# Cross attention as one stream of 208 key tiles: a score tile beside the weighted sum of the tile 17 places back

**Profiler page.** How to read it: one execution, slowest core, us unless ns; L and a number is a source line. 1 busy time by engine, 2 the same in 40 slices (tenths; PEclk the granted TensorE clock), 3 DMA queues, 4 the chain that set the end, 5 groups by cost and what they waited for, 6 DMA issues and landing times. The chain is left out here.

```text
span 1701.2 us, 22665 instructions
## 1 busy us (share of the span) xinstructions
PE 1497.4 (88%) x6882; PEld 1171.7 (69%) x6882; DVE 1134.6 (67%) x1445; ACT 740.2 (44%) x1256; POOL 623.3 (37%) x461
## 2 busy tenths in 40 slices
PE   5999778998999899989998998799989998987548
PEld 4878556776877687768776876587768776766233
DVE  5533784389539943994399447965995499474876
ACT  3422453255325532553355333532553255374555
POOL 3310441066107600850085007521751187251520
PEclk9999888999999999999999999899999998999768
DMA  5751222134313431343044314343344325687000
GB/s 171 221 146 47 75 90 56 35 103 133 105 41 109 127 106 39 109 135 106 31 123 125 102 38 126 109 136 103 109 133 142 96 78 177 216 313 165 3 1 25
DMA packets 112934, 182.96 MB, mean 108 GB/s; under 512 B 11448, under 2 KB 44728, under 8 KB 112848
## 3 DMA queue, kind: packets, MB, share of 16 engines
q1 hardware_dynamic: 104272, 158.44, 29.5%
q0 software_dynamic: 8576, 23.60, 4.9%
HBM read 147.92 MB, written 36.70 MB: 109 GB/s over the span
## 5 line engine op out<-in xcount | busy, mean ns | idle before, releaser
L100 PE MATMUL psum<-p_hi,nat_hi 128*128 128x512 f32 (+1 forms) x832 | 344.9, 415 | 67.3 <-DVE nat_lo L624 38.5
L624 POOL TENSOR_TENSOR nat_lo<-nat_raw,nat_hi 128x512 fp32r<-128x512 f32 x96 | 148.4, 1546 | 593.0 <-ACT nat_hi L564 592.2
L100 PE MATMUL psum<-aq_hi,ct_hi 128*128 128x512 f32 (+1 forms) x832 | 337.2, 405 | 24.6 <-DVE ct_lo L582 24.6
L664 POOL TENSOR_TENSOR acc<-scores,acc 128x512 f32<-128x512 f32 (+1 forms) x176 | 315.2, 1791 | 112.8 <-ACT scores L543 106.7
L102 PE MATMUL psum<-p_hi,nat_lo 128*128 128x512 f32 (+1 forms) x832 | 333.2, 400 | 0.0
L101 PE MATMUL psum<-p_lo,nat_hi 128*128 128x512 f32 (+1 forms) x832 | 333.0, 400 | 0.0
L102 PE MATMUL psum<-aq_hi,ct_lo 128*128 128x512 f32 (+1 forms) x832 | 327.9, 394 | 0.0
L101 PE MATMUL psum<-aq_lo,ct_hi 128*128 128x512 f32 (+1 forms) x832 | 326.8, 393 | 0.0
L531 ACT ACTIVATE scores<-psum 128x512 f32<-128x512 f32 (+1 forms) x208 | 124.2, 597 | 422.4 <-PE psum L102 422.4
L100 PEld LDWEIGHTS psum<-p_hi,nat_hi 128*128 128x128 f32 (+1 forms) x832 | 160.9, 193 | 127.1 <-DVE nat_lo L624 36.7
L617 DVE TENSOR_TENSOR p_lo<-scores,p_hi 128x512 fp32r<-128x512 f32 (+1 forms) x208 | 226.0, 1089 | 24.7 <-ACT p_hi L550 24.7
(11 more groups left out here) (222 smaller groups left out, 1694.2 us busy)
## 6 DMA issues: line engine op xcount, KB each, us to landing
nat_raw<-in_ctx SPq DMA_DIRECT2D x192, 256.0 KB, 3.1
rawt<-in_ctx SPq DMA_DIRECT2D x96, 256.0 KB, 3.5
ctx_sums<-ostage POOLq DMA_DIRECT2D x16, 1024.0 KB, 6.8
aq_raw<-in_L_ffn_w SPq DMA_DIRECT2D x64, 256.0 KB, 3.4
scores<-ctx_sums SPq DMA_DIRECT2D x32, 512.0 KB, 6.7
absorbed_q<-stage SPq DMA_DIRECT2D x32, 448.0 KB, 4.3
aq_raw<-absorbed_q SPq DMA_DIRECT2D x56, 256.0 KB, 3.1
w_quantised<-w_out POOLq DMA_DIRECT2D x32, 128.0 KB, 3.7
```

The lines of the kernel that those rows point to most:

```text
L100: mm(out, wh, xh, start=first, stop=False)
L624: dve.tensor_tensor(nat_lo[0:r, s, :], nat_raw[0:r, s, :], nat_hi[0:r, s, :], ALU.subtract).then_inc(s_nlo[k % 2], 1)
L664: pool.tensor_tensor(acc[0:r, half, :], scores[0:r, half, k, :], before, ALU.add).then_inc(s_sum, 1)
```

**Timings so far.**

| what | before |
|---|---|
| median of 3 runs | 1709.02 us (1707.48 to 1710.52) |
| span of the profiled execution | 1701.2 us |
| TensorE (PE) busy | 1497.4 us (88%), 6882 matmuls |
| VectorE (DVE) busy | 1134.6 us (67%) |
| ScalarE (ACT) busy | 740.2 us (44%) |
| GpSimd (POOL) busy | 623.3 us (37%) |
| mean granted TensorE clock | 0.952 |
| DMA | 182.96 MB, 108 GB/s |

**Reference program.**

```python
def _L0_xattn_ref(x, context, ln_gamma, ln_beta, w_q, w_kv, w_out, b_out, gate):
    xn = _layernorm(x, ln_gamma, ln_beta)                 # x: 8 x 64 x 512
    q = (xn @ w_q).reshape(B, SQ, NUM_HEADS, DIM_HEAD)    # 16 heads of 64
    kv = context @ w_kv                                   # context: 8 x 1601 x 512
    k, v = jnp.split(kv, 2, axis=-1)
    ...
    scores = jnp.einsum('bqhd,bkhd->bhqk', q * SCALE, k)
    attn = jax.nn.softmax(scores, axis=-1)
    out = jnp.einsum('bhqk,bkhd->bqhd', attn, v).reshape(B, SQ, INNER)
    out = out @ w_out + b_out
    return out * jnp.tanh(gate[0])

x = x + _L0_xattn_ref(_layernorm(x, axis=-1), ctx_1024, ...)
x = x + _L0_attn_ref(_layernorm(x, axis=-1), ...)   # causal self attention in bfloat16, 64 long
x = x + _L0_ffn_ref(_layernorm(x, axis=-1), ...)    # 512 -> 2048 -> 512, weights quantised per tensor
```

**Patch.** The three stages and the loops are gone. The 208 tiles (8 batches, 2 halves, 13 tiles) are numbered through, and all engines walk the same unrolled slots: in slot g TensorE computes the scores of tile g + 17, and then the weighted sum of tile g. The transposed context of a batch is kept for both halves (13 tiles of `ct_hi` and `ct_lo`, where there were 2), while `scores` shrinks from 26 to 17 tiles, `p` from 13 to 3, `nat` from 4 to 3, and score banks from 3 to 2. One bank serves all transposes of maxima and sums, one that of the context. VectorE takes all `nat_lo` splits; GpSimd only sums the exponentials. The stores of sums and quantised weights move from GpSimd's queue to SyncE's. Absorbed queries and weights come in pieces of one tile at fixed slots. At the end of the stream the first three pieces of the sums are split ahead of the last unit's scaling, and the value weights one chunk every two slots.

```diff
+LEAD = 4
+AHEAD = KT + LEAD
+TILES = UNITS * KT
+SCORES = KT + LEAD
+PTILES = 3
+NATS = 3
...
+                ("ct_hi", [P, KT, C, P], F32R), ("ct_lo", [P, KT, C, P], F32R),
+                ("scores", [P, SCORES, HALF], F32),
+                ("p_hi", [P, PTILES, HALF], F32R), ("p_lo", [P, PTILES, HALF], F32R),
+                ("nat_hi", [P, NATS, D], F32R), ("nat_lo", [P, NATS, D], F32R),
...
+    def pe_slot(pe, g):
+        n = g + AHEAD
+        if exists(n):
+            t_scores(pe, n)
+        if turned(n + 2):
+            t_tr(pe, ctx_tile(n + 2))
+        if n % KT == 0 and 0 < n <= TILES:
+            t_max_rows(pe, n // KT - 1)
+        if g >= 0 and g % KT == KT - 1:
+            t_den_rows(pe, g // KT)
+        if g >= 0:
+            t_pv(pe, g)
+        if n % KT == 0 and 0 < n <= TILES:
+            t_max_cols(pe, n // KT - 1)
+        if g >= 0 and g % KT == KT - 1:
+            t_den_cols(pe, g // KT)
+
+    def act_slot(act, g):
+        n = g + AHEAD
+        if n % KT == 1 and KT < n <= TILES + 1:
+            a_max(act, n // KT - 1)
+        if g > 0 and g % KT == 0:
+            a_rec(act, g // KT - 1)
+        if exists(g + 2):
+            a_exp(act, g + 2)
+        if exists(g + 1):
+            a_phi(act, g + 1)
+        if exists(g + 2):
+            a_nat(act, g + 2)
+        if piece_at(n) and piece_at(n)[1] < 4:
+            a_aq(act, *piece_at(n))
+        if exists(n):
+            a_scores(act, n)
+        if turned(n + 2):
+            a_ct(act, ctx_tile(n + 2))
+
+    def dve_slot(dve, g):
+        n = g + AHEAD
+        if g > 0 and g % KT == 0:
+            v_out(dve, g // KT - 1)
+        if exists(g + 2):
+            v_sub(dve, g + 2)
+        if exists(g + 1):
+            v_plo(dve, g + 1)
+        if exists(g + 2):
+            v_nat(dve, g + 2)
+        if piece_at(n):
+            v, i = piece_at(n)
+            if i < 4:
+                v_aq(dve, v, i)
+            elif v < UNITS // 2:
+                v_w_max(dve, v, i)
+            else:
+                v_w_quantise(dve, v, i)
...
+        if n % KT == 0 and 0 < n <= TILES:
+            v_mcol(dve, n // KT - 1)
+        if exists(n) and n % KT:
+            v_max(dve, n)
+        if turned(n + 2):
+            v_ct(dve, ctx_tile(n + 2))
+        if g >= 0 and g % KT == KT - 1:
+            v_den(dve, g // KT)
...
         @block.gpsimd
         def _(pool):
...
+            for n in range(TILES):
+                if n % KT:
+                    g_sum(pool, n)
...
         @block.tensor
         def _(pe):
...
+            for m in range(2):
+                t_tr(pe, m)
+            for g in SLOTS:
+                pe_slot(pe, g)
             cross_pe(pe)
```

More of the change, by code:

```diff
@@ L59, in kr, with where, ctx_tile, piece_number @@
     return min(P, SK - k * P)
[L62 to L81, removed]
+def where(n):
+    return n // KT // 2, n // KT % 2, n % KT
+def ctx_tile(n):
+    b, _, k = where(n)
+    return b * KT + k
+def piece_number(v, i):
+    return i - 4 if v == 0 else 4 + 8 * (v - 1) + (i if v < UNITS - 1 else i - 4)
 class Chain:
@@ L230, in prologue @@
     RING = 4
-    (w_raw, wq_hi, wq_lo, wk_hi, wk_lo, xt_hi, xt_lo, x), _ = mem.run(mem.offset["scores"], (
+    (w_raw, wq_hi, wq_lo, wk_hi, wk_lo, xt_hi, xt_lo, x, q_hi, q_lo, wk_raw, gamma, beta), end = mem.run(mem.offset["ct_hi"], (
         ("wq_raw", [P, C, INNER], F32), ("wq_hi", [P, C, INNER], F32R), ("wq_lo", [P, C, INNER], F32R),
         ("wk_hi", [P, J, D], F32R), ("wk_lo", [P, J, D], F32R),
[L234 to L241, removed]
+        ("xt_hi", [P, C, ROWS], F32R), ("xt_lo", [P, C, ROWS], F32R), ("x_pro", [P, RT, D], F32),
+        ("q_pad_hi", [P, 2, 2, ROWS], F32R), ("q_pad_lo", [P, 2, 2, ROWS], F32R),
+        ("wk_raw", [P, C, INNER], F32), ("gamma", [P, D], F32), ("beta", [P, D], F32)))
+    stage = mem.put("stage", [P, RING, NB, 2, SQ], F32, at=max(end, mem.next))
+    ident, ident_bf, mv, std, rawt = (M[n] for n in ("ident", "ident_bf", "mv", "std", "rawt"))
     s_x, s_g, s_b, s_w = M["s_x"], sem("gamma_loaded"), sem("beta_loaded"), sem("wq_then_wk_loaded")
@@ L509, in load_aq, with load_rawt @@
[L509 to L519, removed]
+    MISC, TURN = 3, 2
+    def load_rawt(sp, m):
+        b, k = m // KT, m % KT
+        sp.wait_ge(s_tr, m - RAWT + 1)
+        sp.dma_start(rawt[0:kr(k), m % RAWT, :], ctx_dram[b, k * P:k * P + kr(k), :]).then_inc(s_rawt[m % RAWT], 16)
@@ new lines, in load_nat, with w_piece @@
+    def load_nat(sp, n):
+        b, _, k = where(n)
+        if n >= NATS:
+            sp.wait_ge(s_nlo, n - NATS + 1)
+        sp.dma_start(nat_raw[0:kr(k), n % NATS, :], ctx_dram[b, k * P:k * P + kr(k), :]).then_inc(s_nat[n % NATS], 16)
+    w_rows = [A["L0_ffn_w1"].rearrange("(c p) d -> c p d", p=P), A["L0_ffn_w2"].rearrange("(c p) n -> c p n", p=P)]
+    def w_piece(v, i):
+        n = 4 * (v % (UNITS // 2)) + i - 4
+        return (0, n, 0) if n < HC else (1, (n - HC) // 4, (n - HC) % 4)
@@ new lines, in load_piece, with store_sums @@
+    def load_piece(sp, v, i):
+        q = piece_number(v, i)
+        if q >= 2:
+            sp.wait_ge(s_piece, q - 1)
+        if i < 4:
+            b, half, _ = where((v + 1) * KT)
+            src = absorbed_dram[b - 1, :, i, half * HALF:(half + 1) * HALF]
+        else:
+            w, chunk, cols = w_piece(v, i)
+            src = w_rows[w][chunk, :, cols * D:(cols + 1) * D]
+        sp.dma_start(aq_raw[:, q % 2, :], src).then_inc(s_piece_in[q % 2], 16)
+    def store_sums(sp, u):
+        b, half, _ = where(u * KT)
+        sp.wait_ge(s_o, C * (u + 1))
+        sp.dma_start(sums_dram.rearrange("j p c b n -> p c b j n")[:, :, b, half * (J // 2):(half + 1) * (J // 2), :],
+                     ostage[:, :, :].rearrange("p c (j n) -> p c j n", n=2 * SQ)).then_inc(s_st, 16)
@@ L522, in a_ct @@
                        ACT.Copy).then_inc(s_ct_hi, 1)
[L524 to L529, removed]
-        r = kr(k)
[L531 to L538, removed]
@@ L559, in a_nat @@
[L559 to L570, removed]
@@ L585, in v_max @@
-    def v_max(dve, b, k, half, first=False):
-        r = kr(k)
-        dve.wait_ge(s_out, 2 * KT * b + 2 * k + half + 1)
-        if k == 1:
-            if not first:
-                dve.wait_ge(s_mb, 2 * (b - 1) + half + 1)
-            before = scores[:, half, 0, :]
-        else:
-            dve.wait_ge(s_mx, 2 * (KT - 1) * b + 2 * (k - 2) + half + 1)
-            before = mx[0:r, half, :]
-        dve.tensor_tensor(mx[0:r, half, :], scores[0:r, half, k, :], before, ALU.max).then_inc(s_mx, 1)
@@ L632, in v_den, with a_scores, a_max @@
-    def v_den(dve, u, half, bank):
+    def a_scores(act, n):
+        _, _, k = where(n)
+        r = kr(k)
+        act.wait_ge(s_sc, n + 1)
+        if n >= SCORES:
+            was = n - SCORES
+            act.wait_ge(s_plo, was + 1)
+            act.wait_ge(s_sum, (KT - 1) * (was // KT) + max(was % KT, 1))
+        act.activation(scores[0:r, n % SCORES, :], banks[n % 2][0:r, :], ACT.Copy).then_inc(s_out, 1)
+    def a_max(act, u):
+        act.wait_ge(s_mb, u + 1)
+        if u:
+            act.wait_ge(s_sub, KT * u)
+        act.activation(mb[:, :], banks[MISC], ACT.Copy).then_inc(s_mb_out, 1)
@@ new lines, in a_exp, with a_phi, a_nat @@
+    def a_exp(act, n):
+        r = kr(n % KT)
+        act.wait_ge(s_sub, n + 1)
+        act.activation(scores[0:r, n % SCORES, :], scores[0:r, n % SCORES, :], ACT.Exp).then_inc(s_exp, 1)
+    def a_phi(act, n):
+        r = kr(n % KT)
+        act.wait_ge(s_exp, n + 1)
+        if n >= PTILES:
+            act.wait_ge(s_pv, n - PTILES + 1)
+        act.activation(p_hi[0:r, n % PTILES, :], scores[0:r, n % SCORES, :], ACT.Copy).then_inc(s_phi, 1)
+    def a_nat(act, n):
+        r = kr(n % KT)
+        act.wait_ge(s_nat[n % NATS], 16 * (n // NATS + 1))
+        if n >= NATS:
+            act.wait_ge(s_pv, n - NATS + 1)
+        act.activation(nat_hi[0:r, n % NATS, :], nat_raw[0:r, n % NATS, :], ACT.Copy).then_inc(s_nhi, 1)
@@ new lines, in a_aq, with a_rec, v_ct @@
+    def a_aq(act, v, i):
+        q = piece_number(v, i)
+        act.wait_ge(s_piece_in[q % 2], 16 * (q // 2 + 1))
+        act.wait_ge(s_sc, KT * v)
+        act.activation(aq_hi[:, (v + 1) % 2, i, :], aq_raw[:, q % 2, :], ACT.Copy).then_inc(s_aq_hi, 1)
+    def a_rec(act, u):
+        act.wait_ge(s_db, u + 1)
+        if u:
+            act.wait_ge(s_o, C * u)
+        act.activation(rec[:, :], banks[MISC], ACT.Copy).then_inc(s_rec, 1)
+    def v_ct(dve, m):
+        k = m % KT
+        r = kr(k)
+        dve.wait_ge(s_ct_hi, m + 1)
+        dve.tensor_tensor(ct_lo[:, k, :, 0:r], banks[TURN].rearrange("p (c n) -> p c n", c=C)[:, :, 0:r],
+                          ct_hi[:, k, :, 0:r], ALU.subtract).then_inc(s_ct_lo, 1)
@@ new lines, in v_max, with v_mcol @@
+    def v_max(dve, n):
+        u, k = n // KT, n % KT
+        r = kr(k)
+        dve.wait_ge(s_out, n + 1)
+        if k == 1:
+            if u:
+                dve.wait_ge(s_mb, u)
```

(236 more changed lines are left out.)

618 lines of the change are left out of this document (149 added, 469 removed).

**Forecast.** It took a VectorE loop (6.1 us a slot) just above TensorE's 5.6 us as the bound: 1160 + 56 + 68 gives 1285 us, against 1330 plus some 50 today, about 100 us less; forecast 1606 us, between 1550 and 1665.

**Effect.** The edit saved 8.3% of the run time.

The changed kernel takes 1567.2 us (median of 4 runs, 1564.5 to 1568.3) against 1708.3 us for the kernel before on the same chip: ratio 0.9171, 95% interval 0.9154 to 0.9188, faster by 141 us. The time is in the range of the prediction, 39 us under its likeliest case.

The account below looks back on a forecast made before the run.

Parts of the forecast that it names:

- prologue and tail would stay: Outside the attention stream: the time before and after it was forecast to stay as it was.
- the distance of the instructions: TensorE's time per instruction in the kernel before: 0.206 us in dense scores, 0.234 us over a stretch of both kinds.
- a loop through VectorE in program order: In each full slot: VectorE's operations and its wait for ScalarE limit the slot, 5.8 to 6.4 us, 6.1 in the mean.
- The 191 slots with a score and a sum: Middle of the stream: about 190 full slots forecast to take 1160 us.
- the 17 score-only slots: Slots with scores and no weighted sum: forecast to take 56 us.
- the 17 slots of sums at the end: End of the stream, sums without scores beside them: forecast to take some 68 us.
- with the transposed context: VectorE's loop including the low part of the transposed context, 0.67 us in half the slots: 5.6 us instead of 4.9.
- the 0.9 us for pieces: Added to VectorE's loop in each slot: about 0.9 us for pieces and the work at the end of a unit.
- The subtraction: First operation of VectorE's loop in a slot: priced at 0.7 to 1.0 us.
- The low part of p: Operation of VectorE's loop after ScalarE's exponential and rounding: priced at 1.09 us.
- TensorE's slot: TensorE's work for one tile, 27.2 instructions: 5.6 us at the dense rate, 6.4 us in the kernel before.
- The way to the slower side: In each slot: subtraction waits behind GpSimd's sums, TensorE loses clock; 7.1 us instead of 6.1, 1730 us; chance of slower 0.06.

**Why the prediction was right, and where its size was off.**

**The main cause of the gain is that the kernel before had two kinds of stages with different limits, and the stream has one.** Its stages of weighted sums waited for the elementwise work: with a third of their matmuls left out (177 us of TensorE work) that kernel became only 19 us faster, and TensorE's waits for the low part of the context grew from 63 to 156 us. Its score stages kept TensorE busy 79.7 of 80 us while VectorE had work for 34. With a score tile beside each sum, TensorE is busy 179.7 of 180 us in mid stream. That the gain would come from there, and that prologue and tail would stay, was right: 136.6 of the 137.0 us between the two profiled spans lie in the attention over the context. Of these, 94 us are idle time of TensorE that is gone: in the main its waits for the low part of the context (63 us in all before, and 10 us for the low part of p now), for the transposed context at the start of score stages and for the sums of the exponentials. The other 42 us are the same instructions done in less busy time (1224 us against 1266 us). About 30 of them are the clock, by an estimate from the traces: TensorE was busy at the lower of its two levels, 1.2 GHz, for 77 us before and 17 us after. The prediction summed idle time and clock together by the distance of the instructions and did not name the clock.

**The forecast of what limits a slot was wrong.** The prediction held that a loop through VectorE in program order (subtract, wait for the exponential and for the rounding of p, low parts, maximum) takes 5.8 to 6.4 us, 6.1 in the mean, and lies above TensorE's 5.6 us. Measured, the slot is 5.8 us and it is TensorE's. The loop exists, but below it: with one product of the sums left out, the changed kernel stopped at 5.5 us a slot. When ScalarE then rounded p ahead of the next exponential, which takes nearly all of the wait out of the loop and leaves VectorE's work a slot about as it was (4.0 us, where it was 4.1), the slot fell to 5.0 us. With that order, leaving the product out is worth 160 us of the 177. That the measured time still lies in the range is in part luck: the two limits are so close together that taking one for the other costs little.

**The terms that were mis-sized.** The 191 slots with a score and a sum took 1114 us where 1160 were forecast; the 17 score-only slots took 56 as forecast, and the 17 slots of sums at the end 72 where 68 were. Together that is 1241 us in place of 1285 us, which accounts for the 39 us by which the kernel came out faster than forecast. Most of it is a sum done wrong: the prediction's own terms for the loop add up to 4.5 to 4.8 us and not to 4.9, and with the transposed context to 5.2 to 5.5 and not to 5.6. With the 0.9 us for pieces that is 5.9 us in the mean and not 6.1, which is some 35 us over the stream. Three prices were off as well. The subtraction was priced at 0.7 to 1.0 us, with the upper end from the old sum stages (mean 1.00 us), where GpSimd's operations held it up; now no sum of GpSimd runs at that point and it takes 0.68 us. The low part of p went the other way, from 1.09 to 1.31 us, because it now starts under such a sum in 190 of 208 tiles. And the operations of VectorE start 0.60 us apart when they last 0.68 us in the records: adding up records makes a chain of eight too long by about half a microsecond. TensorE's slot, for its part, was put at 5.6 us from one dense window of 20 us; over 80 us of scores the same kernel ran 376 instructions in 79.7 us, which for the 27.2 instructions of a slot gives the 5.8 us that it is.

**The way to the slower side did not come.** It asked that every subtraction wait behind GpSimd's sums and that TensorE, waiting in each slot, lose its clock. The subtraction was not held up (0.68 us in the mean over all tiles), and the granted clock in mid stream is 1.00. Only at the end, with no scores beside the sums, did the second half of it show in small: TensorE waited for the low part of p nine times, at a granted clock of 0.83 to 0.91 over 60 us. Rounding p first took 19 us from the whole kernel, 14 of them there. The price of this case was also added up wrong: one us more in each of 190 slots is 190 us, which on the forecast of 1606 us gives about 1796 and not 1730 us.

**Taking the splits of the context off GpSimd made little of the gain.** In the kernel before it gave 21 us by itself; with half of the tiles' splits put back on GpSimd the changed kernel lost 11.5 us. What remains of the 141 us, about 120 to 130 us, belongs to the new schedule as a whole. Its parts besides the alternation (no loops, stores on another queue, two score banks) were not tried one by one, so that their share is not shown; what the traces show is which waits went.

**What to carry to other kernels.**

When one stage is limited by one engine and the next by another, put their tiles side by side before speeding up either. Cutting some work of one engine in one stage, and measuring what that is worth (19 of 177 us here), tells whether this engine limits the stage. In an unrolled pipeline, look at the waits inside an engine's own program order: VectorE was 74% busy and still set the length of the slot once TensorE's share was cut, until ScalarE did the operation that VectorE waited for ahead of one that was needed only a slot later. Take the durations of a loop from a place with the neighbours that it will have, and add distances from start to start, not durations.

**What the runs showed of the hardware.**

A VectorE operation with two operands in SBUF, and one of GpSimd that reads SBUF, don't run together. In the changed kernel one slot reads, from the timeline of GpSimd and then of VectorE (start, duration):

```profile
541.49 1.29 POOL L682 TENSOR_TENSOR acc<-scores,acc 128x512 f32<-128x512 f32 x1 [9.93 <-ACT scores L543]
```

```profile
540.06 0.68 DVE L602 TENSOR_TENSOR scores<-scores,mb 128x512 f32<-128x512 f32 x1
541.96 1.37 DVE L609 TENSOR_TENSOR p_lo<-scores,p_hi 128x512 fp32r<-128x512 f32 x1 [1.22 <-ACT p_hi L550]
543.25 0.68 DVE L615 TENSOR_TENSOR nat_lo<-nat_raw,nat_hi 128x512 fp32r<-128x512 f32 x1
```

The low part of p starts 0.47 us after GpSimd's sum and ends 0.55 us after it, about the time that it needs by itself. The Trainium skill says this in "SBUF — State Buffer", section "Who interferes with whom": the pair of ports that the two engines share is an exclusive lock, and whoever comes second is blocked until the first is done. This slot agrees. The kernel before goes beyond it where VectorE's operations follow each other without a pause: a GpSimd sum that started inside a VectorE operation took 4.64 us, where one takes 1.3 us in the changed kernel, and did not get its turn when that operation was done. Five more VectorE operations ran under it, each at its usual 0.68 us, and only the one after VectorE's next pause was slow:

```profile
540.24 4.64 POOL L664 TENSOR_TENSOR acc<-scores,acc 128x512 f32<-128x512 f32 x1
```

```profile
540.63 0.68 DVE L617 TENSOR_TENSOR p_lo<-scores,p_hi 128x512 fp32r<-128x512 f32 x1
...
543.04 0.68 DVE L611 TENSOR_TENSOR scores<-scores,mb 128x512 f32<-128x512 f32 x1
544.13 1.30 DVE L617 TENSOR_TENSOR p_lo<-scores,p_hi 128x512 fp32r<-128x512 f32 x1 [0.41 <-ACT p_hi L550]
```

Two things count in a schedule. In the changed kernel, where VectorE pauses before the sum, the price goes to whichever VectorE operation starts under the sum: over all tiles the median of the low part of p is 1.37 us in the changed kernel and 0.68 us with p rounded first, while that of the low part of the absorbed queries goes from 0.68 to 1.36 us. And it is not a question of which engine has the work: moving 96 of 208 splits from GpSimd to VectorE in the kernel before left VectorE's busy time as it was.

TensorE also loses clock when it waits for its neighbours. With a third of the sums' matmuls taken away and the waits grown, the granted clock of the kernel before fell to 0.901 over the span, from 0.941 to 0.946 in the runs of the kernel before beside it. The Trainium skill, "TensorE: Matmul & The Clock Gate", section "What's actually happening", ties the clock to how busy the engine has been; the runs agree, since fewer matmuls at the same elementwise work gave a lower clock.
